# Attention: the order of the row-maxima units, heads outside and key blocks inside

**Profile.** How to read it: one execution, slowest core, us unless ns; L and a number is a source line. 1 busy time by engine, 2 the same in 40 slices (tenths; PEclk the granted TensorE clock), 3 DMA queues, 4 the chain that set the end, 5 groups by cost and what they waited for, 6 DMA issues and landing times. The chain is left out here.

```text
span 3652.7 us, 50345 instructions
## 1 busy us (share of the span) xinstructions
PE 3380.5 (93%) x18396; PEld 1982.9 (54%) x18396; DVE 2124.7 (58%) x4460; ACT 1659.4 (45%) x3091; POOL 2162.6 (59%) x1523
## 2 busy tenths in 40 slices
PE   6999997999999999999999999999995888869995
PEld 5888884544444444444444454444443676644442
DVE  3232226766666666666766666666641577653554
ACT  2111110665655655555555565566562222225553
POOL 2444441666666666676676666666664554523776
PEclk9999996999999999999999999999997999989998
DMA  4443434110111111011011021011003445538661
GB/s 149 130 144 116 144 94 137 36 48 22 51 48 37 35 48 48 25 48 51 28 51 45 24 58 47 20 56 48 25 10 108 163 169 196 182 122 180 169 156 75
DMA packets 182758, 305.08 MB, mean 84 GB/s; under 512 B 47088, under 2 KB 55664, under 8 KB 180848
## 3 DMA queue, kind: packets, MB, share of 16 engines
q1 hardware_dynamic: 170864, 264.11, 24.8%
q0 software_dynamic: 11648, 37.76, 3.1%
HBM read 186.47 MB, written 114.29 MB: 82 GB/s over the span
## 5 line engine op out<-in xcount | busy, mean ns | idle before, releaser
L563 ACT ACTIVATE probs<-ps_s 128x512 f32<-128x512 f32 (+3 forms) x2560 | 1211.5, 541 | 796.6 <-PE ps_s L713 688.5
L622 POOL TENSOR_TENSOR pairs<-probs 128x1024 f32<-128x1024 f32 (+2 forms) x640 | 1228.6, 1940 | 500.6 <-ACT probs L563 500.6
L649 DVE TENSOR_REDUCE part_max<-ps_m 128x1 f32<-128x512 f32 x1536 | 971.1, 683 | 343.9 <-PE ps_m L703 341.7
L713 PE MATMUL ps_s<-q_st,k_st 98*128 98x512 f32 (+3 forms) x2560 | 993.0, 400 | 7.8 <-ACT probs L563 6.1
L703 PE MATMUL ps_m<-k_st,q_st 96*128 96x512 f32 (+3 forms) x2560 | 959.5, 398 | 37.9 <-DMA ident<-identity 21.5
L713 PEld LDWEIGHTS ps_s<-q_st,k_st 98*128 98x128 f32 x2560 | 480.7, 189 | 562.9 <-ACT probs L563 264.0
L645 DVE CUSTOM_DVE_ANT_0 scratch<-ps_m,causal 128x128 f32<-128x128 f32 (+3 forms) x1024 | 463.3, 486 | 301.4 <-PE ps_m L703 293.9
L703 PEld LDWEIGHTS ps_m<-k_st,q_st 96*128 96x128 f32 x2560 | 489.4, 193 | 244.5 <-DVE part_max L649 131.5
L724 PE MATMUL ps_o<-probs,v_st 128*32 128x512 f32 (+3 forms) x5120 | 601.8, 542 | 0.5 <-POOL probs L606 0.5
L735 PE MATMUL ps_l<-pairs,ones 128*32 128x512 f32 (+1 forms) x2560 | 307.2, 552 | 0.9 <-POOL pairs L622 0.9
L1139 PE MATMUL ps<-a_hi,wo_hi 128*128 128x512 f32 x512 | 213.6, 417 | 91.6 <-DVE a_lo L1101 90.1
(11 more groups left out here) (91 smaller groups left out, 3454.1 us busy)
## 6 DMA issues: line engine op xcount, KB each, us to landing
qk_halves<-halves SPq DMA_DIRECT2D x160, 256.0 KB
q_st<-qk_halves SPq DMA_DIRECT2D x64, 512.0 KB, 4.9
x_in<-x_chunks SPq DMA_DIRECT2D x8, 2048.0 KB, 11.9
q_st<-qk_halves SPq DMA_DIRECT2D x64, 256.0 KB, 3.6
att_o<-o_sb SPq DMA_DIRECT2D x64, 256.0 KB, 2.4
x_hi<-x_high SPq DMA_DIRECT2D x32, 512.0 KB, 4.9
x_lo<-z SPq DMA_DIRECT2D x32, 512.0 KB, 4.1
t_st<-x_hi SPq DMA_DIRECT2D x32, 512.0 KB, 11.6
```

The source lines that it names most:

```text
L563: act.activation(probs[:, x % RING, j, off:CH], ps_s[:, n % SB, off:CH], ACT.Exp, scale=HD ** -0.5).then_inc(exp_done, 1)
L622: pool.tensor_tensor(pairs[:, x // 2 % 2, heads, off:CH], probs[:, (x - 1) % RING, heads, off:CH], probs[:, x % RING, heads, off:CH], ALU. ...
L649: dve.tensor_reduce(part_max[:, j, t, g:g + 1], ps_m[:, bank, 0:w], AX.X, ALU.max).then_inc(m_used, 1)
L713: pe.matmul(ps_s[:, n % SB, off:CH], k_st[0:ROWS + 2, p % 2, kt * P:(kt + 1) * P], q_st[0:ROWS + 2, c, j, off:CH], start=True, stop=True). ...
```

**Timings so far.**

- median of three runs: 3656.92 us (3654.42 to 3656.99)
- profiled execution, its own time: 3654.43 us
- its span: 3652.7 us
- TensorE matmul busy: 3380.5 us (93%)
- TensorE weight load busy: 1982.9 us (54%)
- VectorE busy: 2124.7 us (58%)
- ScalarE busy: 1659.4 us (45%)
- GpSimd busy: 2162.6 us (59%)
- maxima matmuls (L703): 2,560, 959.5 us busy, 398 ns each
- plain maxima (L649): 1,536, 971.1 us busy, 683 ns each
- masked maxima (L645): 463.3 us busy
- score matmuls (L713): 2,560, 993.0 us busy

**Computes.**

```python
# x: [2, 2048, 1024], 32 query heads, 8 key/value heads, head size 32
qkv = x @ w_qkv.T + b_qkv                      # then split, rope on q and k
scores = einsum('bhqd,bhkd->bhqk', q, k) / sqrt(32)
scores = where(causal, scores, -1e20)
attn = softmax(scores, axis=-1)                # needs the maximum of each query row
out = einsum('bhqk,bhkd->bhqd', attn, v) @ w_o.T + b_o
x = layernorm(x + out)
# then a feed-forward of 16 blocks on permuted features (gelu), and
x = layernorm(x + ffn(x))
```

**Modification.** The two inner loops of the list of units change places. Before, a query tile's units go block by block, the four heads of each behind each other. After, they go head by head, the key blocks of each behind each other, so that the masked unit of a head comes after that head's plain ones. The first chunk (c = 0) has one block for each tile, and its order stays.

```diff
-MAXIMA = [(j, t, g) for c in range(CPB) for t in range(c * TPC, (c + 1) * TPC) for g in range(c + 1) for j in range(GRP)]
+MAXIMA = [(j, t, g) for c in range(CPB) for t in range(c * TPC, (c + 1) * TPC) for j in range(GRP) for g in range(c + 1)]
```

**Outcome.** The edit saved 0.72% of the run time.

| | before | after |
|---|---|---|
| median | 3656.22 us | 3629.27 us (3626.75 to 3631.33) |
| profiled execution's span | 3652.7 us | 3626.6 us |
| weight loads of maxima matmuls waiting for VectorE, 700 to 2700 us | 146.7 us, 471 times | 128.0 us, 440 times |

The ratio is 0.9928 with a 95% interval of 0.9916 to 0.9940: 26.3 us are gained. The difference lies in the attention stage. The first score load is at 644.7 us before and 643.8 after, the last one at 2762.0 and 2731.4; so the stage is 29.6 us shorter in these two executions, and the rest of the span 3.4 us longer, with no change to its work. (From the last score load to the end of the span it is 890.8 us before and 895.1 after; in the six other traces of this case, of either order, 894.1 to 900.4.)

The account below looks back on a forecast made before the run. The prediction took TensorE to bound the attention stage. Of about 104 us of stalls truly lost, it took a seventh, 15 us, off the time before, 3656.22 us, for a likeliest 3642 us, range 3618 to 3662.

Parts of the forecast that it names:

- TensorE bounds the stage: In the attention stage, between 1440 and 1700 us, TensorE is busy 257.67 of 260 us, VectorE only 179.09 us.
- about 104 are truly lost: Maxima matmuls' weight loads waiting for VectorE: 0.09 us of each 0.31 us wait is hidden, about 0.22 x 471 = 104 us lost.
- A seventh of that, 15 us: In the attention stage, mixing masked with plain units removes the uneven part of the stalls, a seventh of 104 us, 15 us.
- even smoothing: One masked unit after one to three plain ones keeps VectorE's load near its mean within three PSUM banks' reach.
- So only TensorE's stalls can change: In the attention stage the same 2,560 maxima matmuls and VectorE reductions run in another order, with nothing removed or added.
- The way to the slower side: On steps of four or five units, waits for plain reductions grow by a seventh of 104 us, 3672 us; slower chance 0.16.

**Why the prediction was right, and where it was too small.**

The main cause: TensorE, which bounds the attention stage, stands in its queue for PSUM banks that VectorE still reads, and the new order takes the costliest of those waits away. With all reductions of the maxima cut to half their columns the new order gained 12.7 us in place of 26.3, so about half of the gain hangs on these waits. The largest single part is one query tile: reordering only the tile whose eight units meet the transpose of the maxima (P P P d1 R d1 becomes d1 P d1 P R d1; P a plain unit of 512 columns, d1 a masked one of 128, R the transpose) made the kernel 11.2 us faster. The step with these units, number 24 of 0 to 39, fell from 4.40 to 3.64 us in each of 16 pairs, and the weight loads' waits for VectorE in it from 1.09 to 0.42 us. With halved reductions it still fell, from 3.64 to 3.44 us, so up to 0.20 of its 0.76 us may come from the 384 fewer columns that TensorE has in it.

- TensorE bounds the stage and VectorE, though busy for 69% of it (179.09 of 260 us), stalls it. Right. With the halved reductions the kernel took 3563.73 us against 3659.26, though the matmuls stayed. The Trainium skill, Perfetto Trace Analysis, section "Optimization Strategy", reads a gap that repeats on the engine that should be saturated as a possible sign of too few buffers. The waits of 0.28 to 0.41 us for one of three banks fit that; no run here had more banks.
- Of 147 us of waits about 104 are truly lost, 0.22 us of each 0.31 (0.71 us a us). Well sized on average, a little high: the halved reductions took 129.4 us of these waits out of the stage and made it 89.0 us shorter, 0.69 us a us, or 0.59 if the other waits for VectorE that went with them are counted. But the average hides how different the steps are: in step 24 the waits fell by 0.67 us and the time by 0.76.
- A seventh of that, 15 us, goes with the mixing. The waits fell by 18.7 us (146.7 to 128.0), which at 0.69 is 13 us; and the part of the gain that vanished when the reductions were halved is 26.3 - 12.7 = 13.6 us. The seventh was a guess that happened to fit. The reason behind it was only half right: the gain was not an even smoothing. The waits for plain reductions fell by 37.1 us and those for masked ones rose by 18.4; steps 6 and 35 became 0.22 and 0.13 us longer, and one step gave 12 us.
- "So only TensorE's stalls can change", priced by waits for VectorE alone. This is the step that failed: the sum lacked what the new order does to the share of each step. It changes how many units five of the steps get, and this alone, with the old order kept, gave 9.2 us while the waits for VectorE stayed at 146.5 us. The new order with the old counts gave 16.8 us, though the waits fell by only 13.4 (9 us at 0.69). And with the reductions halved and the waits under 20 us in both orders, 12.7 us of the difference remained. Of the 0.89 us a pair by which those two traces differ, 0.32 lie in the five steps with other counts and 0.57 in steps with as many units as before, but wider or narrower ones. Fifteen predicted, 26.3 measured: the missing 11 us come from these two together, and not from waits at their average price.
- What a unit costs therefore depends on its step. In the old order with the new counts step 7 has two units fewer and became 0.55 us shorter; the 0.39 us that its weight loads waited for VectorE are gone. The two steps that took the units, 5 and 6, grew by 0.14 and 0.04. Step 6 now has 0.58 us of waits for VectorE. But with the old counts its fourth score load (L713) had to idle 0.42 us for ScalarE anyway, which had just copied the output (0.63 us), as this line of the timeline of before shows:

```profile
1325.50 0.19 PEld L713 LDWEIGHTS ps_s<-q_st,k_st 98*128 98x128 f32 x1 [0.42 <-ACT probs L563]
```

  With the new counts (line numbers one higher) the maxima loads of the same step wait and the score load does not:

```profile
1321.84 0.19 PEld L704 LDWEIGHTS ps_m<-k_st,q_st 96*128 96x128 f32 x1 [0.28 <-DVE part_max L650]
1321.94 0.19 PEld L714 LDWEIGHTS ps_s<-q_st,k_st 98*128 98x128 f32 x1
1322.43 0.19 PEld L704 LDWEIGHTS ps_m<-k_st,q_st 96*128 96x128 f32 x1 [0.30 <-DVE part_max L650]
```

  So the sum of the waits can stay while the time falls. That a unit costs so little there because of ScalarE is read from the traces and was not tried by itself.
- The way to the slower side, narrow units no longer giving VectorE a joint rest, is smaller than the gain. Step 6 suggests that it exists: it grew by 0.22 us and has 0.58 us of waits for VectorE where it had none. Step 35 does not: it grew by as much, 0.15 us, with halved reductions; it holds 512 columns more.

Open is what each part of the 12.7 us that stay with halved reductions is due to: the new counts alone gave 9.2 us at full reductions and were not measured at halved ones, and moving columns between steps of equal counts was not tried by itself. The 95% intervals of the single runs are some 4 to 6 us wide to each side.

**What to carry to other kernels.**

Where one engine's queue mixes urgent work with work that needs another engine's buffers, look at the order inside a few buffers' reach: a run of slow consumers in front of something short can cost more than the mean load says, so try alternating slow and fast ones, above all just ahead of units that other work is queued behind. A change of order that feeds a dealing by cumulated loads changes two things; work out the new counts and widths for each step before predicting, and lay the list of units beside the length of each step, since a unit can be nearly free in one step and cost over a quarter of a microsecond in another.

**What the runs showed of the hardware.**

A wait on the weight-load side was worth 0.6 to 0.7 us of time for each us listed, on average (89.0 us for 129.4, or for 150.3 with the other waits for VectorE). A likely reason, not tried, is that the matmul ahead still streams in part of it: two full matmuls start 0.24 us apart.

In the step with the transpose the fourth score load started with that of the stalled transpose, both at 1386.17 us, and their matmuls at 1386.17 and 1386.20. The Trainium skill, TensorE: Matmul & The Clock Gate, section "Step-by-step: what each phase is for", says that weight loads may be pulled ahead but matmuls stay in program order. The trace agrees on the matmuls; this load was not pulled ahead of the stalled one.

VectorE reads a full plain block in 683 ns and half of it in 422, so an estimate from these two is that (2 x 422 - 683) = 161 ns of such a reduction of PSUM do not shrink with its columns.
